# VectorE's order in the middle stage: first box and first mixed unit ahead of the two Fourier reciprocals

### What is the reference?

```python
x = x + _L0_conv_ref(_gn(x), ...)                    # one 3x3 filter on every plane
# layer 1, on _gn(x):
x1 = _c1x1(x, conv1_w)                               # 192 -> 48 channels: x_0, x_05, x_1, 16 each
Fre = _frft2d(x_05, 0.5)                             # fractional Fourier transform of x_05
mag, pha = abs(Fre), angle(Fre)
mag_out = _c1x1(_c3x3(mag * mask1, ...) * mask1 + _c1x1(mag * mask2, ...) * mask2, ...)
pha_out = _c1x1(pha, ...)
ifrft = abs(_frft2d(mag_out * exp(i * pha_out), -0.5))
fre = rfft2(x_1)                                     # plain Fourier transform of x_1
mo, po = _c1x1(abs(fre), conv_1_w, ...), _c1x1(angle(fre), conv_1_w, ...)
x_1o = irfft2(mo * exp(i * po))
x_0o = _c1x1(x_0, conv_0_w, ...)
x = x + _c1x1(concatenate([x_0o, ifrft, x_1o]), conv2_w)
```

### Which lines change?

In VectorE's program `inverse(4)` moves behind `box_out(0)` and `mixed_out(0)`, and `inverse(5)` behind `whole(1)`, ahead of `signs(4)`. On ScalarE `turned_out(3)` moves ahead of `arctan(4)` and `arctan(5)`; on GpSimd `tangent(5)` moves behind `fraction(0)` and `fraction(1)`. No instruction is added, removed or changed.

```diff
@@ ScalarE
                 turned_out(1)
                 turned_out(2)
+                turned_out(3)
                 arctan(4)
                 arctan(5)
-                turned_out(3)
                 for j in range(4):
                     sine(j)
@@ GpSimd
                 tangent(4)
-                tangent(5)
                 fraction(0)
                 fraction(1)
+                tangent(5)
                 fraction(2)
@@ VectorE
                 phase(2)
                 phase(3)
-                inverse(4)
-                inverse(5)
                 box_out(0)
                 mixed_out(0)
+                inverse(4)
                 box_out(1)
                 box_out(2)
                 whole(0)
                 mixed_out(1)
                 box_out(3)
                 whole(1)
+                inverse(5)
                 signs(4)
                 conv_out(0)
```

### What did one profiled run look like?

The page is one execution under the profiler, slowest core; times in us unless marked ns, Lnnn a source line. Parts: engine busy times, 40 slices in busy tenths (PEclk is TensorE's granted clock), DMA queues, the critical chain, the costliest instruction groups (busy, mean ns, idle before and its releaser), DMA issues.

```text
span 6090.9 us, 80275 instructions
## 1 busy us (share of the span) xinstructions
PE 5425.3 (89%) x27160; PEld 3996.2 (66%) x27160; DVE 3585.3 (59%) x6883; ACT 1854.0 (30%) x2880; POOL 782.2 (13%) x613
## 2 busy tenths in 40 slices
PE   7798897988979889798898988989899898998988
PEld 4584865848658486575856758567585674856747
DVE  7554575546755467464674655646556475564754
ACT  2321413224142241422314223242332423314232
POOL 0200302003020030200202002030120301203011
PEclk9899998999989999899998999999999999999989
DMA  8358093681936819267192762927629186291852
GB/s 201 100 149 225 22 268 85 162 212 26 266 83 169 205 32 264 79 184 190 48 257 70 203 171 69 247 59 212 162 75 246 54 217 157 81 245 49 222 151 83
DMA packets 1382049, 913.38 MB, mean 150 GB/s; under 512 B 31640, under 2 KB 1276904, under 8 KB 1375336
## 3 DMA queue, kind: packets, MB, share of 16 engines
q1 hardware_dynamic: 1381608, 907.70, 57.4%
HBM read 454.59 MB, written 452.98 MB: 149 GB/s over the span
## 4 chain that ended last, share of the span: by engine, by line
issue 86%; POOL 10%; PE 2%; POOLq 0%; DVE 0%; ACT 0%; DVEq 0%; ACTq 0%
POOL area L901 2%; POOL area L897 2%; POOL area L905 2%; POOL area L915 2%; POOL area L909 1%; POOL area L947 1%; PE ps L740 1%; PE ps L680 0%; PE ps L681 0%; PE ps L696 0%; PE ps L697 0%; PE ps L627 0%; PE ps L728 0%; PE ps L646 0%; POOLq L900 0%
## 5 line engine op out<-in xcount | busy, mean ns | idle before, releaser
L897 POOL TENSOR_TENSOR area<-area 128x512 f32<-128x512 f32 (+1 forms) x96 | 128.1, 1334 | 4422.9 <-ACT area L805 4422.9
L740 PE MATMUL ps<-blk_o,area 98*128 98x128 f32 x6144 | 692.4, 275 | 0.0
L740 PEld LDWEIGHTS ps<-blk_o,area 98*128 98x128 f32 x6144 | 688.6, 192 | 0.0
L498 PE MATMUL ps<-image,band 128*128 128x384 f32 x1536 | 629.1, 491 | 0.0
L500 PE MATMUL ps<-image,band 128*128 128x381 f32 x1536 | 616.8, 483 | 0.0
L499 PE MATMUL ps<-image,band 128*128 128x381 f32 x1536 | 616.8, 483 | 0.0
L1151 DVE COPY area<-ps 128x512 f32<-128x512 f32 x128 | 125.4, 1017 | 807.2 <-PE ps L596 807.2
L1106 DVE SCALAR_TENSOR_TENSOR image<-ps,rstd,image 128x768 f32<-128x768 f32 x384 | 387.9, 1010 | 323.6 <-PE ps L500 323.6
L1109 DVE BATCH_NORM_STATS2 yparts<-image 128x6 f32<-128x384 f32 x1024 | 522.4, 552 | 17.5
L1285 DVE TENSOR_TENSOR image<-image,ps 128x1024 f32<-128x1024 f32 x384 | 469.1, 1222 | 105.4 <-PE ps L740 82.6
L499 PEld LDWEIGHTS ps<-image,band 128*128 128x128 f32 x1536 | 292.1, 190 | 203.2
(11 more groups left out here) (186 smaller groups left out, 9002.8 us busy)
## 6 DMA issues: line engine op xcount, KB each, us to landing
y_px<-image SPq DMA_DIRECT2D x512, 384.0 KB, 5.1
out<-image SPq DMA_DIRECT2D x256, 768.0 KB, 7.5
image<-x SPq DMA_DIRECT2D x192, 768.0 KB, 9.3
area<-y_px SPq DMA_DIRECT2D x96, 1024.0 KB, 12.5
area<-y_px SPq DMA_DIRECT2D x128, 512.0 KB, 9.0
area<-x SPq DMA_DIRECT2D x64, 768.0 KB, 8.4
x_px<-area SPq DMA_DIRECT2D x224, 192.0 KB, 3.1
area<-x_px SPq DMA_DIRECT2D x256, 128.0 KB, 2.5
```

What stands on the lines that cost most here:

```text
L498: mm(o, band[:, 1, :], x, start=True, stop=False)
L740: last = mm(o[:, :, :, i], turned[0:T, (2 * v + bank) * (w // 2) + i, :], blk_o[0:T, c:c + m, :], start=i == 0, stop=True, skip_group_chec ...
```

### How long did it take before?

| | before |
|---|---|
| median of 3 runs | 6096.11 us (6075.84 to 6098.14) |
| profiled execution | 6093.12 us, span 6090.9 us |
| TensorE busy | 5425.3 us (89%) |
| VectorE busy | 3585.3 us (59%) |
| ScalarE busy | 1854.0 us (30%) |
| GpSimd busy | 782.2 us (13%) |
| mean granted TensorE clock | 0.943 of full speed |

### What happened to the run time?

Change in run time: +0.95%.

| | before | after |
|---|---|---|
| median | 6093.41 us (6075.84 to 6098.14, 4 runs) | 6146.04 us (6135.62 to 6151.42, 4 runs) |
| ratio of after to before | | 1.0095, 95% interval 1.0072 to 1.0117 |
| profiled execution, span | 6090.9 us | 6144.1 us |
| mean granted TensorE clock | 0.943 | 0.943 |
| middle stages, sum of 16 images | 529.8 us | 585.8 us |

The change makes the kernel 52.6 us slower. Worked out from the two traces, the middle stage, counted from the start of TensorE's first turn of a unit to the start of its first product of the way back, took 33.1 us in each image before and 36.3 to 36.9 us after. The 16 stages together grew by 56.0 us; the span grew by 53.2 us. So the whole loss lies in this stage.

The account below looks back on a forecast made before the run. VectorE's in-order queue was taken to end the middle stage: 7.57 us lost less 4.63 won back gives 2.94 us, or 4.03 if the last wait stays; 3.5 taken, times 16 images, 56 us: 6152 us, range 6118 to 6182.

Parts of the forecast that it names:

- The term for the lost time: VectorE before the first box and first mixed unit: 7.57 us lost but for a copy of the box.
- The term for the time won back: VectorE's later waits in the middle stage: filling them wins back up to 4.63 us; the last, 1.09, probably stays.
- four later waits of VectorE: VectorE's waits later in the middle stage, 0.93 + 1.10 + 1.51 + 1.09 = 4.63 us, which the shift can win back.
- the slack of the sines: ScalarE: the second reciprocal's arctangent, ahead of all sines, has slack; no cost was given for it.
- a link that the forecast had wrong: End of the middle stage: GpSimd's last product, awaited by TensorE, was said to hang on VectorE's last rounding.
- The forecast's other side: TensorE's mixing, not VectorE's queue, sets the end: stage shrinks 1 us, 16 us in all, to 6080 us; faster 0.06.

### Why the forecast held in its sum, and which of its steps missed

The forecast was 6152 us (6118 to 6182), slower by 3.5 us in each of 16 images; the kernel took 6146.04 us where it had taken 6093.41, and the middle stage, from TensorE's first turn of a unit to its first product of the way back, grew by 3.5 us an image on average (529.8 to 585.8 us over the 16).

**The main cause is the place of the first reciprocal.** In the old order VectorE did it while TensorE turned and mixed the first unit, that is, in time in which nothing else was ready for VectorE. In the new order VectorE's queue, which is served in order, stood at the first box for 6.06 us and at the first mixed unit for 1.67 us, and did the same 3.40 us of reciprocal afterwards, with TensorE waiting for what came behind it. With that one reciprocal put back and all the rest of the change left in place, the stages took 530.3 us in all and the kernel 1.0012 times its old time (0.9995 to 1.0029): 3.5 us an image hang on its place. With the orders on ScalarE and GpSimd changed and both reciprocals back, the stages took 529.8 us; the kernel took 1.0015 times its old time, and those 9 us, outside the stage, stay open. The Trainium skill, PSUM — Partial Sum Buffer, section "Engine vs sequencer instructions", calls the queues of VectorE, ScalarE and GpSimd "strict FIFO"; the trace agrees, since VectorE stood idle for 6.06 us in front of a box that was not ready, while the first reciprocal's input was there before that wait began (ScalarE had ended it at 2558.06 us, the wait ran from 2558.24 to 2564.30).

**The term for the lost time was right.** 7.57 us were forecast for the idle time in front; 6.06 + 1.67 = 7.73 us were measured.

**The term for the time won back was too small, by about one microsecond.** The forecast let four later waits of VectorE win back 3.5 to 4.6 us and took 3.5 us of growth for what is left. It left out two more waits. Before, VectorE waited 0.18 + 0.93 + 0.62 + 1.10 + 1.51 + 1.09 = 5.43 us in the rest of the stage, after only 1.06 us, as the forecast said, ahead of the fourth unit. 4.37 us of waits were won back, and in addition the small operation ahead of the second reciprocal took 0.69 us where it had taken 1.73 beside a GpSimd product. VectorE's last rounding came 2.51 us later, not 3.5.

**The step that failed was the slack of the sines.** The forecast said that the second reciprocal's arctangent, which stands ahead of all sines on ScalarE and came later with the reciprocal, "has slack", and put it at nothing. The slack was too small: the sines started 8.4 us later, the second imaginary product on GpSimd then ran beside VectorE's first real product, and the pair of real products took 3.44 us in place of 2.36. That is 1.08 of the 3.59 us in the image that was looked at. It reaches the end of the stage by a link that the forecast had wrong: GpSimd's last products do not hang on VectorE's last rounding itself, but on the convolution's third evacuation, which VectorE does behind the rounding and that pair. 2.51 + 1.08 came out close to 3.5 because the two errors cancelled, which was luck. With the first reciprocal back in front and the second late, the pair still took 3.43 us, and the last rounding came 1.04 us earlier than before the change on average: the late place of the second reciprocal gained on VectorE about what it lost by the late sines. Taking the second arctangent out from ahead of the sines brought the pair back to 2.34 us, but only 0.6 us an image were regained on average, since GpSimd's products then ran beside the last rounding (0.96 us in place of 0.43).

**The other reasons fall.** The forecast's other side was that TensorE's mixing sets the end, so that the stage shrinks by 1 us because the first unit is freed earlier. It was freed 1.4 us earlier, 9.74 us after the first turn instead of 11.13, and the stage still grew: TensorE's waits for VectorE ahead of the last box and of the fourth unit rose from 4.9 to 24.0 us and from 10.7 to 30.9 us over the kernel. The second reciprocal's new place is not the cause either. With it left there and the first put back, the kernel was as fast as before; with it moved earlier, straight behind the first in the first one's new place, the kernel took 6197.68 us, 1.0184 times its time before the change, where a fall of TensorE's clock adds to the wait. TensorE's mean granted clock was 0.943 before and after.

### What carries over to other kernels?

On an engine that serves its queue in order, long work that is ready belongs in front of work that is not (3.5 us an image here): read from the timeline when the input of each entry comes, not only which entry others wait for. An operation that others wait for is no reason to put it first if the engine would only stand there; what the move can win back later is, in the main, the waits that the engine has behind it, of which 4.37 of 5.43 us came back here. When a move makes something late that "has slack", look also at what it will then run beside: here the late work met a pair of products that took 3.44 us in place of 2.36.

### What did the runs show of the hardware that was not expected?

VectorE and GpSimd slow each other down in this stage. One real product (two SBUF inputs, 128x512) took 0.69 us where it started ahead of GpSimd's product and 1.50 us where that was already running; GpSimd's last fraction took 1.71 us beside the second real product, where the one before it had taken 1.27; a sign operation with one input (L1164) took 0.42 us alone (128x512) and 1.50 us where a GpSimd product was already running (128x520). The reciprocal took 3.40 us either way: of the two before the change, the first ran beside a sum of GpSimd, which took 1.27 us, and the second ran alone. The Trainium skill, SBUF — State Buffer, section "SBUF: two separate sides", describes this, for VectorE operations with two SBUF inputs among others, as a lock that whichever starts first holds for its whole instruction, the other one blocking; the trace agrees for the products (1.50 us is about 0.69 plus what was left of a GpSimd product, an estimate from the rows).

TensorE came through waits of 1.50 and 1.93 us in this stage at a granted clock of 1.00, the level of 2.4 GHz (the convolution piece behind the first took 3.49 us). With both reciprocals straight behind the first mixed unit it waited 5.49 us, the granted clock in the 6 us behind the wait read 0.54, and the same piece took 5.92 us. Behind that wait this piece alone took 2.43 us more.
